# Memory layer's opening: norm in batch pairs (b, b+4), two projections among the norm's last products, late scalings moved

## The diff under test

The norm goes by pairs (0,4), (1,5), (2,6), (3,7) instead of (0,1), (2,3), (4,5), (6,7). The results are read back in that order, and the experts' layer before it reads batches 0 and 4 first. The banks are new: centers in 0 and 1 or 5 and 6, turned results and variances in 2 and 7 or 3 and 4, and the last variances in 2 and 7. Both late pairs' results are turned before the third centers. The wait for all scalings ahead of the projections goes: projection 0 of unit 0 stands between the last two variance products, projection 1 behind the last. Pairs 0 and 1 are scaled before the third multiply, pairs 2 and 3 behind place_z of the opening step. Ln is issued per batch, Square, Exp and the multiply per pair over a strided view.

```diff
+    first_pair = done // 2
+    pair_batches = lambda p: (p, p + B // 2)
+    pair_view = lambda a, p: a.rearrange("p (s b t) -> p b s t", s=2, b=B // 2)[:, p]
+    cent_banks = lambda p: (PQ, PQ + 1) if p % 2 else (KB, KB + 1)
+    result_banks = lambda p: (PR, PR + 1) if p % 2 else TURNS
+    var_banks = lambda p: TURNS if p == 3 else result_banks(p)
...
-        read_results(sp, s, range(2, B))
+        read_results(sp, s, (1, 5, 2, 6, 3, 7))
...
-        norm_pe(pe, s, done, arrive=arrive)
-        pe.wait_ge(affine, ONE + B)
-        pe.wait_ge(consts, ONE + 4)
...
+        def norm():
+            turn_results(0)
+            centers(0)
+            turn_results(1)
+            centers(1)
+            variances(0)
+            variances(1)
+            pe.wait_ge(s.logged, ONE + first_pair + 1)
+            turn_results(2)
+            pe.wait_ge(s.logged, ONE + first_pair + 2)
+            turn_results(3)
+            pe.wait_ge(s.normed, ONE + done + 2)
+            centers(2)
+            pe.wait_ge(s.normed, ONE + done + 4)
+            centers(3)
+            variances(2)
+            pe.wait_ge(affine, ONE + 2)
+            project(0, 0)
+            pe.wait_ge(s.logged, ONE + first_pair + 3)
+            variances(3)
+            project(0, 1)
+            pe.wait_ge(s.logged, ONE + first_pair + PAIRS)
+            pe.wait_ge(consts, ONE + 4)
...
         def opening_step():
-            project(0, 0)
-            project(0, 1)
             for n in range(4):
                 project(0, n + 2)
                 values(0, n)
-            scores(0, 0, (affine, ONE))
+            scores(0, 0, (s.normed, ONE + done + B))
...
-            scores(0, 1, (affine, ONE))
+            scores(0, 1, (s.normed, ONE + done + B))
+            pe.wait_ge(affine, ONE + B)
...
-        norm_act(act, s, done, twice=True)
+        act.preload_act_table_set("natural_log_exp_and_others")
...
+        def norm():
+            squares(0)
+            squares(1)
+            roots(0)
+            roots(1)
+            squares(2)
+            squares(3)
+            roots(2)
+            exponent(0, 0)
+            roots(3)
+            exponent(0, 1)
+
         def opening_step():
-            exponent(0, 0)
-            exponent(0, 1)
...
-        norm_dve(dve, s, done, arrive=arrive)
-        for b in range(B):
-            dve.wait_ge(s.normed, ONE + done + b + 1)
-            dve.tensor_scalar(s.xn[:, batch(b)], s.xn[:, batch(b)], s.ln_g, s.ln_b, ALU.mult, ALU.add).then_inc(affine, 1)
-        dve.wait_ge(consts, ONE + 4)
...
+        def norm():
+            add_results(0)
+            add_results(1)
+            norm_pair(0)
+            add_results(2)
+            norm_pair(1)
+            add_results(3)
+            scale_pair(0)
+            scale_pair(1)
+            norm_pair(2)
+            take_projection(0, 0)
+            norm_pair(3)
+            dve.wait_ge(consts, ONE + 4)
...
         def opening_step():
-            for n in range(6):
+            for n in range(1, 6):
...
             place_z(0)
+            scale_pair(2)
+            scale_pair(3)
             density_math(0)
```

More of the change, by code:

```diff
@@ L1242, in infini_layer @@
     KB, PR, PQ, TURNS = 0, 3, 5, (2, 7)
+    first_pair = done // 2
[4 more added lines that the diff above has]
+    var_banks = lambda p: TURNS if p == 3 else result_banks(p)
+    banks = lambda pair: s.psum[:, pair[0]:pair[1] + 1, :]
     def cnt(u, per_unit, n):
@@ L1314, in _, with turn_results, centers, variances @@
     def _(pe):
[L1315 to L1319, removed]
-            pe.wait_ge(result_added, ONE + 2 * p + 2)
-        norm_pe(pe, s, done, arrive=arrive)
-        pe.wait_ge(affine, ONE + B)
-        pe.wait_ge(consts, ONE + 4)
+        def turn_results(p):
+            for b, bank in zip(pair_batches(p), result_banks(p)):
+                turn_arrived(pe, s, b, 16, s.bank(bank)).then_inc(arrived, 1)
+        def centers(p):
+            pe.wait_ge(result_added, ONE + 2 * p + 2)
+            for b, bank in zip(pair_batches(p), cent_banks(p)):
+                mm = pe.matmul(s.bank(bank), s.cent[:, :], s.x[:, batch(b)], start=True, stop=True)
+            mm.then_inc(s.cent_ready, 1)
+        def variances(p):
+            pe.wait_ge(s.squared, ONE + first_pair + p + 1)
+            for b, bank in zip(pair_batches(p), var_banks(p)):
+                mm = pe.matmul(s.bank(bank), s.avg[:, :], s.rs[:, batch(b)], start=True, stop=True)
+            mm.then_inc(s.var_ready, 1)
+        def norm():
[21 more added lines that the diff above has]
+            pe.wait_ge(consts, ONE + 4)
         def project(u, n):
@@ L1551, in closing_step @@
             out_projected(u)
+        norm()
         opening_step()
@@ L1561, in _, with squares, roots @@
         act.activation(betas[:, 1, :], s.mem_beta, ACT.Sigmoid, scale=-1.0).then_inc(beta_ready, 1)
-        norm_act(act, s, done, twice=True)
+        act.preload_act_table_set("natural_log_exp_and_others")
+        def squares(p):
+            act.wait_ge(s.cent_ready, ONE + first_pair + p + 1)
+            act.activation(pair_view(s.rs, p), banks(cent_banks(p)), ACT.Square).then_inc(s.squared, 1)
+        def roots(p):
+            act.wait_ge(s.var_ready, ONE + first_pair + p + 1)
+            for b, bank in zip(pair_batches(p), var_banks(p)):
+                last = act.activation(s.rs[:, batch(b)], s.bank(bank), ACT.Ln, bias=s.eps[:, 1:2], scale=1.0 + EPS)
+            last.then_inc(s.logged, 1)
+            act.wait_ge(s.logged, ONE + first_pair + p + 1)
+            act.activation(pair_view(s.rs, p), pair_view(s.rs, p), ACT.Exp, scale=-0.5).then_inc(s.rstd_ready, 1)
         def exponent(u, n):
@@ L1739, in _, with add_results, norm_pair, scale_pair @@
         dve.wait_ge(beta_math, ONE + 3)
[L1741 to L1744, removed]
-        norm_dve(dve, s, done, arrive=arrive)
-        for b in range(B):
-            dve.wait_ge(s.normed, ONE + done + b + 1)
-            dve.tensor_scalar(s.xn[:, batch(b)], s.xn[:, batch(b)], s.ln_g, s.ln_b, ALU.mult, ALU.add).then_inc(affine, 1)
-        dve.wait_ge(consts, ONE + 4)
+        def add_results(p):
+            for n, (b, bank) in enumerate(zip(pair_batches(p), result_banks(p))):
+                dve.wait_ge(arrived, ONE + 2 * p + n + 1)
+                dve.tensor_tensor(s.x[:, batch(b)], s.x[:, batch(b)], s.bank(bank), ALU.add).then_inc(result_added, 1)
+        def norm_pair(p):
+            dve.wait_ge(s.rstd_ready, ONE + first_pair + p + 1)
+            dve.tensor_tensor(pair_view(s.xn, p), banks(cent_banks(p)), pair_view(s.rs, p), ALU.mult).then_inc(s.normed, 2)
+        def scale_pair(p):
+            dve.wait_ge(s.normed, ONE + done + 2 * p + 2)
+            for b in pair_batches(p):
+                dve.tensor_scalar(s.xn[:, batch(b)], s.xn[:, batch(b)], s.ln_g, s.ln_b, ALU.mult, ALU.add).then_inc(affine, 1)
+        def norm():
[11 more added lines that the diff above has]
+            dve.wait_ge(consts, ONE + 4)
         every = lambda q: q.unsqueeze(1).to_broadcast([P, US, 4])
@@ L2054, in _ @@
             sp.wait_ge(stored[u], TILES_MOE // 2 * 32)
-        read_results(sp, s, range(2))
+        read_results(sp, s, s.first_read)
     @block.tensor
@@ L2532, in build @@
             s.next_counters = [] if s.last else next(bodies[n + 1])
+            s.first_read = (0, B // 2) if layers[n + 1:n + 2] == ["infini"] else (0, 1)
             with scopes[n]:
```

## The computation

```python
# x: (8, 512, 128); the program norms every layer's input, and this layer norms once more
x = x + memory(layernorm(x), w_qkv, w_out, ln_g, ln_b, mem_beta)

def memory(x, w_qkv, w_out, ln_g, ln_b, mem_beta):
    xn = (x - mean(x)) / sqrt(var(x) + 1e-5) * ln_g + ln_b
    q, k, v = split(xn @ w_qkv, 3)            # 16 heads of 64
    qr, kr = rope(q), rope(k)
    mem, z = zeros, 1e-6
    for segment of 32 tokens, in order:       # 16 segments
        sdpa = softmax(causal(qr @ kr.T / 8)) @ v
        sq, sk = elu(q) + 1, elu(k) + 1
        out = beta * (sq @ mem) / (sq @ z + 1e-6) + (1 - beta) * sdpa
        mem = mem + sk.T @ (v - (sk @ mem) / (sk @ z))
        z = z + sum(sk)
    return concat(out) @ w_out
```

## Baseline

| what | value |
|---|---|
| median of 3 runs | 2067.71 us (2058.89 to 2068.0) |
| profiled execution, time | 2064.46 us |
| profiled execution, span | 2062.6 us |
| TensorE busy | 1723.6 us (84%) |
| VectorE busy | 1489.2 us (72%) |
| ScalarE busy | 1014.0 us (49%) |
| GpSimd busy | 873.4 us (42%) |
| granted TensorE clock, mean | 0.923 |

### Profiler output for the unedited kernel

How to read it: one execution, slowest core, us unless ns; L and a number is a source line. 1 busy time by engine, 2 the same in 40 slices (tenths; PEclk the granted TensorE clock), 3 DMA queues, 4 the chain that set the end, 5 groups by cost and what they waited for, 6 DMA issues and landing times. The chain is left out here.

```text
span 2062.6 us, 63139 instructions
## 1 busy us (share of the span) xinstructions
PE 1723.6 (84%) x26252; PEld 1018.7 (49%) x26252; DVE 1489.2 (72%) x2794; ACT 1014.0 (49%) x1745; POOL 873.4 (42%) x875
## 2 busy tenths in 40 slices
PE   6999999997389579998888889888874796899976
PEld 2222222223278346766666677666653683333432
DVE  4888888882756388888888888888837462677874
ACT  3677877875112355545444544444431112656653
POOL 1444444430634175656555655555505441112110
PEclk7899999998689779999999999999996896999998
DMA  6930000002122100000000000000021221000000
GB/s 242 417 135 1 2 1 1 2 1 93 40 61 64 46 7 19 19 19 10 20 19 16 15 21 20 9 18 19 19 87 47 58 69 50 0 0 6 11 10 16
DMA packets 55429, 88.19 MB, mean 43 GB/s; under 512 B 10112, under 2 KB 42240, under 8 KB 54784
## 3 DMA queue, kind: packets, MB, share of 16 engines
q1 hardware_dynamic: 50048, 73.90, 10.2%
q0 software_dynamic: 5120, 10.53, 1.6%
HBM read 27.47 MB, written 46.43 MB: 36 GB/s over the span
## 5 line engine op out<-in xcount | busy, mean ns | idle before, releaser
L1095 DVE TENSOR_REDUCE work<-psum 128x1 f32<-128x512 f32 x512 | 325.7, 686 | 68.8 <-PE psum L933 55.7
L1026 ACT ACTIVATE work<-psum 128x512 f32<-128x512 f32 x512 | 277.7, 596 | 91.8 <-PE psum L944 79.2
L933 PE MATMUL psum<-work 32*128 32x512 bf16 x1024 | 197.4, 394 | 13.3 <-POOL work L875 6.0
L944 PE MATMUL psum<-work 32*128 32x512 bf16 x1024 | 200.3, 384 | 9.8 <-ACT work L1026 9.8
L1678 POOL TENSOR_TENSOR work<-work,w 128x512 f32<-128x512 f32 x128 | 139.5, 1090 | 112.0 <-DVE work L1763 106.8
L1329 PE MATMUL psum<-xn,w 128*128 128x256 f32 x512 | 148.0, 414 | 43.9 <-DVE work L1767 34.3
L1566 ACT ACTIVATE work<-psum 128x512 f32<-128x512 f32 x128 | 76.5, 598 | 213.1 <-PE psum L1329 212.3
L1688 POOL TENSOR_TENSOR work<-work 64x512 f32<-64x512 f32 x128 | 162.4, 1269 | 17.4 <-PE psum L1351 9.6
L2175 POOL DMA_INDIRECT moe_out<-work x96 | 98.3, 1024 | 117.8 <-DVE work L2390 98.0
L956 PE MATMUL psum<-work 128*32 128x512 f32 x1024 | 138.1, 612 | 4.9 <-ACT work L1026 4.9
L933 PEld LDWEIGHTS psum<-work 32*128 32x128 bf16 x1024 | 44.9, 92 | 192.7 <-DVE work L1095 116.0
(11 more groups left out here) (332 smaller groups left out, 3884.0 us busy)
## 6 DMA issues: line engine op xcount, KB each, us to landing
moe_in<-sq SPq DMA_DIRECT2D x64, 512.0 KB, 6.2
sq<-work SPq DMA_DIRECT2D x320, 32.0 KB
work<-expert_w SPq DMA_DIRECT2D x2, 4624.0 KB, 14.5
work<-moe_in SPq DMA_DIRECT2D x52, 129.0 KB, 2.2
rs<-moe_out SPq DMA_DIRECT2D x16, 256.0 KB, 4.3
w<-weights SPq DMA_DIRECT2D x1, 3440.0 KB, 13.2
x<-x_in SPq DMA_DIRECT2D x4, 512.0 KB, 5.4
out<-x SPq DMA_DIRECT2D x8, 256.0 KB, 2.0
```

The costliest lines, as they stand in the source:

```text
L933: mm = pe.matmul(bank_of("max", n), qop[rows(r), Q % QBUF, part, qt * P:(qt + 1) * P], kop[rows(r), Q // KV % 2, part, :], start=part == 0 ...
L944: mm = pe.matmul(bank_of("exp", n), kop[rows(r), Q // KV % 2, part, kt * P:(kt + 1) * P], qop[rows(r), Q % QBUF, part, :], start=part == 0 ...
L1026: act.activation(E[:, kt % 2, r, :], bank_of("exp", n), ACT.Exp).then_inc(exped, 1)
L1095: dve.tensor_reduce(mx[:, Q % 2, qt, r:r + 1], bank_of("max", n), AX.X, ALU.max).then_inc(maxed, 1)
```

## On the chip

Change in run time: -0.67%.

| | before | changed |
|---|---|---|
| median of 6 executions each | 2063.07 us | 2047.72 us (2042.52 to 2055.26) |
| ratio, 95% interval | 1 | 0.9933 [0.9905, 0.996] |
| profiled execution, time | 2064.46 us | 2055.26 us |
| profiled execution, span | 2062.6 us | 2053.4 us |
| granted clock, mean | 0.923 | 0.929 |

The kernel became faster, by 15.4 us between these medians. The two profiled executions differ by 9.2 us only. They are single executions, and that of the changed kernel was the slowest of its six, so a place has to be compared with the same place. The layer opened at 679.90 us in the trace before and at 674.03 us after. A second and a third trace of the unchanged kernel opened at 674.52 and 674.20 us, so that offset of 5.9 us did not come back and belongs to no part of the change.

What follows compares the result with a forecast made beforehand. The opening was taken as bound by a TensorE, ScalarE and VectorE chain, with GpSimd pacing what follows. About 9 us saved there reach the end: 2067.7 becomes 2058.5 us, range 2051 to 2064.5.

Steps and rivals of the forecast that it cites:

- the base: Starting time of the sum: 2067.7 us for the kernel before, from which about 9 us were taken to reach 2058.5 us.
- the chain through root, multiply and all scalings ends the opening: Layer opening, 679.9 to 715.78 us: fourth ScalarE root, 1.23 us multiply and eight scalings of 3.73 us precede the projections.
- unit 0 needs only batches 0 and 4: Opening: both batches are normed and scaled in VectorE's 6.10 us wait for the third root, so scaling leaves the path.
- the two projections fit in the norm: Norm: first projection between variances near 705; VectorE takes projection 0 to 710.6 and projection 1 to 714.1.
- nothing moves up to the third pair's centers: Norm up to 697.24 us: times stay as before; only the fourth centers end earlier, near 703 instead of 704.6.
- the clock as a microsecond or two: Less broken opening: a higher granted clock could add a microsecond or two to the gain.
- 8.5 us at the cosine product of projection 2: After VectorE's uptakes and key sums: this product starts near 714.8 instead of 723.26, 8.5 us earlier.
- the gain is carried on behind the opening, because GpSimd paces it: After the second rope, some 9 us earlier: GpSimd works 9.57 of 10 us, so about 9 us reach the end.
- the clock might fall for longer once projections are spread between waits: First projections, clock 0.50 before: steps behind lose the opening's gain, giving 2070 us; slower by over 0.5% had chance 0.05.

## Review

### Why the prediction was partly right and missed its range

The forecast was 2058.5 us with a range of 2051 to 2064.5, a gain of about 9 us. Measured were 2047.72 us at first, 3.3 us under the range, and 15.4, 16.2 and 10.6 us less than the kernel before by medians in three sets of executions (ratios 0.9933, 0.9915 and 0.9932). The direction was right and so was the way in which the opening gets shorter; three sizes were off: one step of the opening, the gain outside it, and the base. To the outcome that came, a gain of over half a per cent, the prediction had given 0.34, and 0.61 to a smaller change.

The main cause of the gain is that the opening of the layer is shorter. From the first turned result to the first density product it took 66.14, 65.95 and 66.02 us before, and 55.76, 55.54 and 55.65 us with the change: 10.4 us. Kernels that undo parts of the change divide this:

- The new order of the norm alone, with scalings and projections behind it, took 64.68 us: 1.4 us.
- Taking the scalings off the path as well, 60.91 us: 3.8 us more. In the kernel that keeps them there they ran 3.73 us between the last multiply and the first projection.
- Putting the first two projections and their uptake inside the norm, which is the whole change, 55.65 us: 5.3 us more. About 0.8 us of this is, by an estimate, the half clock at which the first projection ran when it stood behind the norm.

The steps of the prediction:

- That the chain through root, multiply and all scalings ends the opening, and that unit 0 needs only batches 0 and 4: right. Four scalings now lie in a VectorE wait and four run beside the density product. With those last four put back right behind the fourth multiply, the opening was 2.1 us longer; the prediction had counted 2.2 for them.
- That the two projections fit in the norm: right, and at no cost. The fourth multiply ended 30.83 us after the first turned result, and 30.66 with the projections moved out. The prediction had put it at 32.0.
- That nothing moves up to the third pair's centers: this step failed, in size, through the clock. Both late results are now turned ahead of those centers, TensorE waits 0.37 us instead of 2.23, and the clock stays at the full 2.4 GHz. The centers took 1.96 us instead of 3.62, and ended 19.68 us after the first turned result instead of 20.96. The prediction kept the old start and length and only set the fourth centers 1.6 us earlier. With the last results turned late again, TensorE idled 2.47 us, a stretch at half clock came back, the centers took 3.47 us, and the opening was 2.9 to 3.1 us longer. The prediction mentioned the clock as a microsecond or two and left it out of the sum. Its 8.5 us at the cosine product of projection 2 (its first VectorE operation) measured 10.1 us: 1.2 us of the difference stood already at the fourth multiply, and the remaining 0.4 in what follows it, where the uptake of a projection took 1.9 us and three operations of 0.7 had been counted.
- That the gain is carried on behind the opening, because GpSimd paces it: right as far as the density product. GpSimd worked 22.95 of the 24.93 us from the fourth multiply to the density product, and 10.1 us had become 10.4 there. Behind it the prediction put nothing, as the steps are unchanged; that term is taken up below.
- That the clock might fall for longer once projections are spread between waits: the opposite happened. It was granted at half for 32 us of the old opening and for 14.7 us of the new one. The Trainium skill (TensorE: Matmul & The Clock Gate, Part 1, What's actually happening) says that "the default state is throttled, and activity releases the throttle"; the trace agrees, since the same 233 matmuls of the opening with shorter waits between them ran at a mean granted clock of 0.87 instead of 0.76, and kept TensorE busy 39.30 us instead of 44.17.
- The base: the sum was taken from a median of 2067.71 us over three executions. Over six executions, these three among them, its median was 2063.07 us, and in later sets 2061.84, 2060.82 and 2060.08 us. So 4.6 us of the first difference between forecast and result were in the base.

Of the 10.8 us between 2058.5 and 2047.72, then, 4.6 are the base, 1.2 are the opening (10.4 instead of 9.2), and 5.0 lie outside the opening. From a base of 2063.07 us the same gain and range would have been 2053.9 us and 2046.4 to 2059.9, which holds the result. So the failed step in the opening would not have been enough to miss the range; the base and the time outside the opening were the larger terms.

That part outside the opening, which the prediction put at nothing, is smaller over more executions but does not go away. The mean of the three median gains is 14.0 us. Over all executions on record, 18 of the changed kernel had a mean of 2047.6 us and 94 of the kernel before 2060.9: 13.3 us, give or take 2.0 by their scatter, against 10.4 in the opening. So some 3 us are left, between 1 and 5.

The traces don't show where. The kernel before opened at 679.90, 674.52 and 674.20 us, the changed one at 674.03, 674.99 and 676.79. Two of the three profiled executions of the changed kernel were the slowest of their six (2055.26 and 2054.41 us), with 741.9 and 738.9 us in the fifteen later units. The third took 2045.64 us, at the median of its set, with 732.2, against 735 to 737 before.

The clock of the executions fits, without being shown as the cause: the mean granted clock was 0.931 over the 18 of the changed kernel and 0.925 over the 88 of the kernel before for which it is on record. That is 281 and 307 us at half clock, about 27 us less, of which the opening has 17. Among executions of one and the same kernel, 1 us more at half clock goes with 0.3 to 0.4 us more time, so the other 9 or 10 us would be worth 3 to 4 us; this is an estimate from these executions. Why the clock should be higher outside the opening stays open, and with it the cause of these 3 us.

### What to carry to other kernels

When a stage waits for a whole batch of inputs, look at what its first unit reads. Here, pairing the inputs by that let the scalings leave the path, which gave 3.8 of 10.4 us, and let the first products of the next stage move into the waits of the last, which gave 5.3 and cost the stage in front 0.2 us at most. The Trainium skill (Perfetto Trace Analysis, Optimization Strategy) says that a kernel whose most-contended engine changes over time may gain by interleaving those regimes, and this opening agrees: TensorE worked 24.93 of 30.83 us in the new norm, 22.97 of 32.14 in the old.

Count such a move at both clock levels. A product that begins after idle time may cost its half-clock price: two projections behind 3.82 us of idle TensorE took 3.62 us, and 2.06 inside the norm. Then ask how much of it the next engine waits for; here it was the first of the two alone. And take a base from more than three executions when the effect is half a per cent.

### What the runs showed of the hardware that was not expected

- Two projections, the first of the layer, took 1.03 us each between other products, and 3.62 us together after 3.82 us of idle TensorE. The third centers took 1.96 us after an idle of 0.37 us, and 3.47 to 3.62 us after 2.23 to 2.47.
- The places of the low clock repeat. In three traces of the kernel before it fell 17.3, 17.1 and 17.1 us after the first turned result for 3.4 us, and 30.9, 30.7 and 30.8 us after it for 13.7. In three traces of the changed kernel both of these were absent. One more stretch of 13.7 us began 58.2, 58.0 and 58.1 us after the first turned result before, and 48.1, 47.8 and 47.9 us after it in the changed kernel: it moved forward with the work.
- Later in the run they don't repeat. The same 15 units of the same kernel took 732.2 to 741.9 us, with 23.0 to 36.7 us of low clock, a spread of 9.7 us, nearly what the whole change gained in its opening (10.4).
